# Reordering the five engine programs of a fused selective-scan, feed-forward and attention kernel

## The chip, the cores and the metric

The kernel runs on one core of one Trainium2 chip. The metric is the device time of one execution in microseconds (us). The matrix engine is called PE, the vector engine DVE, the scalar engine ACT, the GpSimd engine POOL, and SP is the engine whose queue issues the DMA transfers. The five engines run programs of their own and meet only in semaphores.

## The reference

Four sequences (batches) of 256 tokens pass through four residual steps. `x` is (4, 256, 256), the context is (4, 256, 128).

```
x = x + ssm(ctx, layernorm(x))        # in_proj, causal conv of 4 taps, silu -> u;  dt = softplus(...), B, C from u
                                      #   state = state * exp(dt*A) + (dt*u)*B   (16 states, 256 channels, 256 steps)
                                      #   y = sum_n state*C + D*u, times silu(layernorm(x))
x = x + ffn0(layernorm(x))            # rows rounded to 8 bits, ternary gate/up/down (1024 wide), silu(gate)*up,
                                      #   Walsh-Hadamard transform of 1024, rounded again, down projection
x = x + attn(layernorm(x), ctx)       # softmax of query times key of the context, applied across the 256 features
x = x + ffn1(x)                       # layernorm, rounded, ternary 256->1024, gelu, layernorm, rounded, 1024->256
```

## The kernel before

Everything lies in SBUF: 128 partitions hold either 128 channels (scan) or 128 tokens (feed-forward). A unit of work is a *task*, a small function such as `scan(b, s)`. The order of the tasks is written out by hand in five strings, `PE_ORDER`, `ACT_ORDER`, `DVE_ORDER`, `POOL_ORDER` and `SP_ORDER`; each engine walks its string and emits each task's waits and instructions. An engine works strictly in its own order, so a task that waits holds up everything behind it on that engine, also what could already run.

**Start.** The softmax matrices of the four batches (`sm_qk`, `sm_energy`, `sm_max`, `sm_exp`, `sm_norm`, `sm_turn`, `sm_copy`), the convolution (`conv`, L445; `silu_u`, L723), the B, C and dt rows (`xdbl`, `copy_xd`, `dt_rows`, `exp_dt`, then `one_plus` on POOL, `lost` on DVE L918, `ln_dt` on ACT L750, `residue` on POOL L1279, `softplus` on DVE L927, `dt_u` on DVE L934). `z_stats(b)` (L941 to L946) takes the row statistics of x, which `root_z` and `mean_z` turn into the scales of `silu_z`. B and C of a batch go through a small DRAM buffer (`store_bc`, L398) and return broadcast to all 128 partitions, four states at a time, into two slots each: `load_b` (L406) and `load_c` (L415). The five weight matrices of 1 MB (`load_weight`, L394) are made ternary on the chip: `weight_abs` and `weight_sign` (ACT), `weight_sums` and `weight_means` (PE), `weight_scales` and `weight_center` (DVE), `weight_round` (POOL).

**The scan.** A batch has 8 steps, four groups of four states times two halves of the channels. A step g is: `drive` on POOL (G = B * dt*u, L1288, three slots), `decay` on ACT (exp(dt*A) into HP, L771 and L773, two slots), `scan` on DVE (L1001, in place in HP), `read_out` on DVE (Z = C * HP, L1011, two slots), `pair` on POOL (adds halves of Z, L1298), `ysum` on PE (L481). Four slots tie them together:

```
L771  act.wait_ge(s_z, g - 1)            # decay g waits for read_out g-2
      pool.wait_ge(s_scan, g - NG + 1)   # drive g waits for scan g-3
      dve.wait_ge(s_pair, g - NZ + 1)    # read_out g waits for pair g-2
      sync.wait_ge(s_z, T * (n - NBC + 1))   # load_c n waits until slot n % 2 has been read out
```

**The rows.** Work on tokens goes in five parts: batches 0 to 2 are parts 0 to 2, and the two halves of batch 3 are parts 3 and 4. In a part: `gate_y` (DVE L1022), `turn_y`, `rows_x1`, `root`, `quant1` (DVE L1055 to L1071), `turn_q1`, `fix_q1` (L1079), then four tasks each of `gate_up` (PE L584), `gate_silu` (ACT L819) and `times_up` (DVE L1089), `stages` (POOL, for parts 3 and 4 DVE), `turn_x`, `copy_x`, `hadamard` (PE L608), `scales2`, `quant_y`, `quant2`, `turn_q2`, `down`, `rows_x2`, `attend`, `rows_x3`, `centre3`, `range3`, `fc` (L675), `gelu` (ACT L867), `hidden_stats`, `root4`, `centre4`, `turn_h`, `range4`, `project` (L701), `rows_out`, `store`. The row work of batch b lies between the scan steps of batch b+1; parts 3 and 4 have no scan to lie beside and form the tail.

## Time and profile before

| | us |
|---|---|
| median of 3 runs (lowest, highest) | 340.82 (339.84, 341.97) |
| the profiled execution, its own time | 340.7 |
| its span, first to last instruction | 338.9 |
| busy: PE, DVE, ACT, POOL | 251.3, 261.3, 204.9, 194.8 |
| mean granted PE clock, share of full speed | 0.899 |

The span is 1.8 us shorter than the execution's own time. A busy time is the sum over an engine's instructions; what is left of the span is idle, and the profile says for each idle stretch what ended it ("issue" where no releaser is visible). Page lines of grouped instructions give the mean duration of one instruction in ns.

### The profile page before, as it was taken

The page shows a single profiled execution, that of the slowest core. Times are in us where ns is not written, and L with a number is a line of the kernel's source. Part 1 is how long each engine was busy: PE and PEld are TensorE (multiplying, and loading weights), DVE is VectorE, ACT ScalarE, POOL GpSimd, SP SyncE. Part 2 cuts the span into 40 slices and gives each one's busy share as a digit, 9 for nine tenths or more (in the row PEclk, how much of TensorE's full clock was granted, in tenths as well). Part 3 has the DMA queues.
Part 4 walks back from the last instruction along what each step waited for, and adds up shares of the span by engine and source line. Part 5 has one row for each costly group of instructions (what it writes and reads, how often), then busy time and mean ns, then how long its engine had stood idle before and what let it go on. Part 6 is the DMA issues. An engine that isn't in the chain of part 4 may idle for free.

```text
span 338.9 us, 3866 instructions
## 1 busy us (share of the span) xinstructions
PE 251.3 (74%) x1052; PEld 168.0 (50%) x1052; DVE 261.3 (77%) x473; ACT 204.9 (60%) x377; POOL 194.8 (57%) x157
## 2 busy tenths in 40 slices
...
GB/s 152 297 345 187 89 311 70 124 0 1 3 120 69 0 0 187 17 148 85 77 0 131 0 119 146 126 0 1 0 102 103 0 2 0 0 31 3 15 3 31
DMA packets 9734, 26.21 MB, mean 77 GB/s; under 512 B 2024, under 2 KB 4208, under 8 KB 9072
## 3 DMA queue, kind: packets, MB, share of 16 engines
...
## 4 chain that ended last, share of the span: by engine, by line
PE 34%; issue 17%; DVE 16%; POOL 16%; DMA 9%; ACT 7%; SPq 1%; DVEq 0%; POOLq 0%; ACTq 0%
POOL G L1288 7%; DMA BS<-bc 5%; POOL PR L1298 5%; PE R L701 4%; PE R L584 4%; PE R L608 3%; PE R L445 3%; PE Y L481 3%; DVE Z L1011 3%; DVE HP L1001 2%; DMA bc<-XD 2%; DMA CS<-bc 2%; ACT HP L773 2%; PE R L498 1%; ACT SG L819 1%
## 5 line engine op out<-in xcount | busy, mean ns | idle before, releaser
L1288 POOL TENSOR_TENSOR G<-BS,DTU 128x1024 f32<-128x1024 f32 x32 | 74.9, 2352 | 11.5 <-DVE DTU L934 4.7
L1001 DVE TENSOR_TENSOR_SCAN HP<-HP,G 128x1024 f32<-128x1024 f32 x32 | 73.0, 2289 | 4.6 <-POOL G L1288 3.4
L1298 POOL TENSOR_TENSOR PR<-Z 128x512 f32<-128x512 f32 x32 | 41.2, 1294 | 23.7 <-DVE Z L1011 14.7
L773 ACT ACTIVATE HP<-DT,ANEG 128x255 f32<-128x255 f32 x128 | 53.0, 460 | 0.1
L481 PE MATMUL Y<-PR,EYE 128*128 128x256 f32 x128 | 40.7, 457 | 8.1 <-POOL PR L1298 8.1
L1011 DVE TENSOR_TENSOR Z<-CS,HP 128x1024 f32<-128x1024 f32 x32 | 38.5, 1215 | 1.9 <-issue 1.5
L481 PEld LDWEIGHTS Y<-PR,EYE 128*128 128x128 f32 x128 | 28.2, 232 | 18.3 <-POOL PR L1298 12.1
L1267 POOL TENSOR_TENSOR RS<-VE,MHALF 128x2 f32<-128x2 f32 (+1 forms) x15 | 10.1, 675 | 37.7 <-DVE VE L1035 36.3
L675 PE MATMUL R<-WFC,X3T 128*128 128x512 f32 x52 | 25.5, 612 | 6.8 <-ACT HG L867 4.9
L608 PE MATMUL R<-HAD,XTS 128*128 128x256 f32 x112 | 27.9, 404 | 1.4 <-ACT XTS L826 1.4
L701 PE MATMUL R<-WPR,HT 128*128 128x256 f32 x112 | 25.8, 383 | 3.1 <-DVE XO L1229 3.1
L608 PEld LDWEIGHTS R<-HAD,XTS 128*128 128x128 f32 x112 | 21.8, 200 | 6.2 <-ACT XTS L826 2.8
L819 ACT ACTIVATE SG<-R,GA 128x512 f32<-128x512 f32 x14 | 9.6, 687 | 24.3 <-PE R L584 24.3
L701 PEld LDWEIGHTS R<-WPR,HT 128*128 128x128 f32 x112 | 20.8, 190 | 7.0 <-DVE XO L1229 3.9
L1089 DVE TENSOR_TENSOR XM<-SG,R 128x512 f32<-128x512 f32 x14 | 9.6, 684 | 14.6 <-ACT SG L819 14.6
L771 ACT ACTIVATE HP<-ZERO 128x4 f32<-128x4 f32 x32 | 5.4, 169 | 22.0 <-DVE Z L1011 18.1
L867 ACT ACTIVATE HG<-R,S 128x512 f32<-128x512 f32 x13 | 8.9, 687 | 15.6 <-PE R L675 15.6
L1316 POOL TENSOR_TENSOR HA<-XM 128x512 f32<-128x512 f32 x12 | 15.0, 1272 | 5.3 <-DVE XM L1089 5.3
L675 PEld LDWEIGHTS R<-WFC,X3T 128*128 128x128 f32 x52 | 8.9, 189 | 17.8 <-ACT HG L867 8.8
L1253 POOL TENSOR_TENSOR ZRS<-ZVE,MHALF 128x2 f32<-128x2 f32 x4 | 3.3, 818 | 23.8 <-DVE ZVE L946 23.8
L584 PE MATMUL R<-WG,QT 128*128 128x512 bf16 x28 | 11.3, 494 | 6.9 <-ACT SG L819 3.9
L498 PE MATMUL R<-HT 128*128 128x256 f32 x16 | 6.2, 529 | 13.0 <-ACT HT L783 13.0
...
## 6 DMA issues: line engine op xcount, KB each, us to landing
...
```

What stands on the lines that cost most here:

```text
L481: mm = pe.matmul(Y[:, c, :], EYE[:, :], PR[:, g % 2, n, :], start=False, stop=(q == QUADS - 1 and n == 1), skip_group_check=True)
L584: mm = pe.matmul(bank_a(p, r), QT[:, t, k, :], w[:, k, i * 512:(i + 1) * 512], start=(k == 0), stop=(k == 1))
L608: mm = pe.matmul(bank_a(p, i)[:, m * 2 * P:(m + 1) * 2 * P], XTS[:, t, 4 * i + 2 * m + e, :], HAD[:, e, :], start=(e == 0), stop=(e == 1))
L675: mm = pe.matmul(bank_m(p, j % 2), X3T[:, t, k, :], WFC[:, k, i * 512:(i + 1) * 512], start=(k == 0), stop=(k == 1))
L701: mm = pe.matmul(bank_m(p, 0)[:, 0:D], HT[:, t, c, :], WPR[:, c, :], start=(c == 0), stop=(c == G8 - 1))
L773: i = act.activation(HP[:, g % 2, n, 1:L], DT[:, b % 2, c, 1:L], ACT.Exp, scale=ANEG[:, c, NQ * q + n:NQ * q + n + 1])
L819: act.activation(SG[:, n % 2, :], bank_a(p, 0), ACT.Silu, scale=GA[:, t:t + 1]).then_inc(s_sg, 1)
L1001: dve.tensor_tensor_scan(hh, hh, G[:, g % NG, :, :].rearrange("p n l -> p (n l)"), 0.0, ALU.mult, ALU.add).then_inc(s_scan, 1)
L1011: dve.tensor_tensor(Z[:, g % NZ, :, :], CS[:, n % NBC, :, :], HP[:, g % 2, :, :], ALU.mult)\
L1288: pool.tensor_tensor(G[:, g % NG, :, :], BS[:, n % NBC, :, :], DTU[:, b % 2, c, :].unsqueeze(1).to_broadcast([P, NQ, L]), ALU.mult).then_i ...
L1298: pool.tensor_tensor(PR[:, g % 2, :, :], Z[:, g % NZ, 0:2, :], Z[:, g % NZ, 2:4, :], ALU.add).then_inc(s_pair, 1)
L1316: pool.tensor_tensor(HA[:, t, 4 * i:4 * i + 4, :], XM[:, t, 0:4, :], XM[:, t, 4:8, :], op)\
```

## The change

Only the five strings differ. Each holds exactly the tasks that it held before (PE 194, DVE 209, POOL 130, ACT 173, SP 62); no task, wait, shape or buffer is different. The new strings take one line less, so each line number behind them is one lower in the changed kernel (L1001 becomes L1000).

The core of the diff: the head of SP's string, DVE's scans of batch 0, DVE's gates of batch 0, and POOL's tasks around `root 2 0`.

```diff
 SP_ORDER = """
-load_ctx 0, load_qk, load_ctx 2, load_ctx 1, load_eye, load_conv, load_small, load_weight 0, load_x 3,
-load_had, load_weight 2, load_ctx 3, load_weight 1, load_x 0, load_weight 3, load_x 1, store_bc 0, load_c 0 0,
-load_b 0 0, load_b 0 1, load_b 0 2, store_bc 1, load_b 0 3, load_x 2, load_c 0 1, load_weight 4, load_c 0 2,
...
-store_bc 3, load_b 3 1, load_c 2 3, load_c 3 0, load_b 3 0, store 0 1, load_c 3 1, load_b 3 2, load_c 3 3,
-load_b 3 3, load_c 3 2, store 1 0, store 2 0, store 1 1, store 2 1, store 3 0, store 4 1
+load_ctx 0, load_qk, load_ctx 1, load_conv, load_ctx 2, load_x 1, load_weight 1, load_small, load_eye,
+load_x 0, load_weight 2, store_bc 0, load_weight 0, load_b 0 0, load_c 0 0, load_b 0 1, load_ctx 3,
+load_weight 3, load_x 2, load_b 0 2, load_c 0 1, load_weight 4, load_b 0 3, load_c 0 2, load_c 0 3, load_x 3,
...
+load_c 2 2, store 0 1, load_b 3 0, load_c 3 0, load_b 3 1, load_c 2 3, load_c 3 1, store 0 0, load_b 3 2,
+load_b 3 3, load_c 3 2, load_c 3 3, store 1 1, store 1 0, store 2 0, store 3 0, store 2 1, store 4 1
...
 DVE_ORDER = """
-lost 0, softplus 0, sm_norm 2, dt_u 0, scan 0 0, scan 0 1, read_out 0 0, read_out 0 1, scan 0 2, scan 0 3,
...
-times_up 0 1, times_up 0 2, scan 1 0, times_up 0 3, scan 1 1, read_out 1 0, read_out 1 1, scales2 0 0,
...
+eye_bf16, sm_norm 2, softplus 0, dt_u 0, scan 0 0, read_out 0 0, scan 0 1, read_out 0 1, scan 0 2,
...
+scan 1 0, times_up 0 1, read_out 1 0, times_up 0 2, z_stats 2, z_stats 3, times_up 0 3, scan 1 1, read_out 1 1,
...
 PE_ORDER = """
-sm_turn 3, ysum 0 6, ysum 0 7, turn_y 0, weight_means 1, turn_q1 0, skip 1, gate_up 0 0, gate_up 0 1, xdbl 2,
...
+weight_means 2, ysum 0 6, ysum 0 7, turn_y 0, weight_means 1, conv 2, turn_q1 0, gate_up 0 0, gate_up 0 1,
```

On DVE, the first scans of batch 0 stand so in the kernel before (the scan is listed as SCALAR_TENSOR_TENSOR with HP and G, `read_out` as Z<-CS,HP; NMX is `sm_max 3`, ZST to ZVE `z_stats 2`, WMEAN `weight_scales 0`):

```order
L934 TENSOR_TENSOR DTU<-DT,U 128x512
L1001 SCALAR_TENSOR_TENSOR HP<-HP,G 128x1024 x2
L1011 TENSOR_TENSOR Z<-CS,HP 128x1024 x2
L1001 SCALAR_TENSOR_TENSOR HP<-HP,G 128x1024 x2
L950 TENSOR_REDUCE NMX<-R 128x2
L941 BN_STATS ZST<-X 128x6 x2
L944 BN_AGGR ZMV<-ZST 128x2 x2
L946 TENSOR_SCALAR ZVE<-ZMV 128x2
L1011 TENSOR_TENSOR Z<-CS,HP 128x1024
L967 TENSOR_SCALAR WMEAN<-R 128x3
```

and so in the changed one:

```order
L933 TENSOR_TENSOR DTU<-DT,U 128x512
L1000 SCALAR_TENSOR_TENSOR HP<-HP,G 128x1024
L1010 TENSOR_TENSOR Z<-CS,HP 128x1024
L1000 SCALAR_TENSOR_TENSOR HP<-HP,G 128x1024
L1010 TENSOR_TENSOR Z<-CS,HP 128x1024
L1000 SCALAR_TENSOR_TENSOR HP<-HP,G 128x1024
L1010 TENSOR_TENSOR Z<-CS,HP 128x1024
L1000 SCALAR_TENSOR_TENSOR HP<-HP,G 128x1024
L1010 TENSOR_TENSOR Z<-CS,HP 128x1024
L1000 SCALAR_TENSOR_TENSOR HP<-HP,G 128x1024
L1010 TENSOR_TENSOR Z<-CS,HP 128x1024
L966 TENSOR_SCALAR WMEAN<-R 128x3
```

Each of the first five scans is now followed by its read-out; `z_stats 2` has left this stretch and `sm_max 3` stands behind the weight scales.

On DVE, from `fix_q1 0` through the four `times_up 0` (XM<-SG,R), before:

```order
L1079 TENSOR_SCALAR QT<-R 128x512
L1089 TENSOR_TENSOR XM<-SG,R 128x512 x3
L1001 SCALAR_TENSOR_TENSOR HP<-HP,G 128x1024
L1089 TENSOR_TENSOR XM<-SG,R 128x512
L1001 SCALAR_TENSOR_TENSOR HP<-HP,G 128x1024
L1011 TENSOR_TENSOR Z<-CS,HP 128x1024 x2
```

and in the changed kernel:

```order
L1078 TENSOR_SCALAR QT<-R 128x512
L1088 TENSOR_TENSOR XM<-SG,R 128x512
L1000 SCALAR_TENSOR_TENSOR HP<-HP,G 128x1024
L1088 TENSOR_TENSOR XM<-SG,R 128x512
L1010 TENSOR_TENSOR Z<-CS,HP 128x1024
L1088 TENSOR_TENSOR XM<-SG,R 128x512
L940 BN_STATS ZST<-X 128x6 x2
L943 BN_AGGR ZMV<-ZST 128x2 x2
L945 TENSOR_SCALAR ZVE<-ZMV 128x2
L940 BN_STATS ZST<-X 128x6 x2
L943 BN_AGGR ZMV<-ZST 128x2 x2
L945 TENSOR_SCALAR ZVE<-ZMV 128x2
```

The first scan and read-out of batch 1 and the statistics of x for batches 2 and 3 now stand between the four `times_up`.

On POOL, around `root 2 0` (the RS row just ahead of PR in the first piece, and just ahead of HD<-HG in the second), before:

```order
L1288 TENSOR_TENSOR G<-BS,DTU 128x1024
L1267 TENSOR_TENSOR RS<-VE,MHALF 128x2
L1298 TENSOR_TENSOR PR<-Z 128x512
L1288 TENSOR_TENSOR G<-BS,DTU 128x1024 x2
L1298 TENSOR_TENSOR PR<-Z 128x512
L1288 TENSOR_TENSOR G<-BS,DTU 128x1024
L1345 TENSOR_SCALAR HD<-HG,NM 128x1024
```

and in the changed kernel:

```order
L1287 TENSOR_TENSOR G<-BS,DTU 128x1024 x3
L1297 TENSOR_TENSOR PR<-Z 128x512
L1266 TENSOR_TENSOR RS<-VE,MHALF 128x2
L1344 TENSOR_SCALAR HD<-HG,NM 128x1024
L1336 TENSOR_TENSOR RS<-VE,MHALF 128x1
L1297 TENSOR_TENSOR PR<-Z 128x512
L1287 TENSOR_TENSOR G<-BS,DTU 128x1024 x2
```

Three drives of batch 3 now come ahead of `root 2 0`, and what follows it is `centre4 1 0` (HD), which waits for `hidden_mean 1 0`, a DVE task that stands behind `quant1 2`.

## Rows read from the trace of the kernel before

**Rows 1.** Busy by engine in six stretches between landmarks of DVE's program.

```profile
33.80:78.10 44.30, 24.88 (x84) 18.05 (x84) 40.07 (x36) 36.95 (x64) 36.72 (x24) 0.74 0.33 114
78.10:101.20 23.10, 15.86 (x40) 6.63 (x40) 13.62 (x26) 12.34 (x22) 11.75 (x8) 0.68 0.17 44
101.20:154.70 53.50, 38.88 (x160) 25.89 (x160) 45.77 (x76) 36.72 (x70) 41.85 (x33) 0.90 0.21 71
154.70:216.20 61.50, 47.87 (x216) 32.99 (x216) 53.43 (x82) 37.80 (x77) 44.93 (x33) 0.94 0.26 82
216.20:279.50 63.30, 50.24 (x220) 33.21 (x220) 55.28 (x95) 34.32 (x63) 41.40 (x34) 0.89 0.12 36
279.50:338.90 59.40, 51.23 (x245) 35.09 (x244) 42.62 (x124) 23.15 (x36) 10.79 (x16) 1.00 0.03 12
```

The columns are: stretch and its length, then busy us (and instructions) of PE, PE's weight loads, DVE, ACT and POOL, the granted PE clock, the DMA share and GB/s.

**Rows 2.** The page's costliest groups: drive, scan, pair, read-out.

```profile
L1288 POOL TENSOR_TENSOR G<-BS,DTU 128x1024 f32<-128x1024 f32 x32 | 74.9, 2352 | 11.5 <-DVE DTU L934 4.7
L1001 DVE TENSOR_TENSOR_SCAN HP<-HP,G 128x1024 f32<-128x1024 f32 x32 | 73.0, 2289 | 4.6 <-POOL G L1288 3.4
L1298 POOL TENSOR_TENSOR PR<-Z 128x512 f32<-128x512 f32 x32 | 41.2, 1294 | 23.7 <-DVE Z L1011 14.7
L1011 DVE TENSOR_TENSOR Z<-CS,HP 128x1024 f32<-128x1024 f32 x32 | 38.5, 1215 | 1.9 <-issue 1.5
```

**Rows 3.** DVE's timeline, 24 to 30 us.

```profile
24.67 0.75 DVE L941 BATCH_NORM_STATS2 ZST<-X 128x6 f32<-128x256 f32 x2 [1.31 <-DMA X<-in_x]
...
28.42 0.69 DVE L927 TENSOR_TENSOR DT<-WB,RELU 128x512 f32<-128x512 f32 x1 [1.89 <-POOL RELU L1279]
```

**Rows 4.** POOL's timeline, 22 to 32 us.

```profile
25.93 1.16 POOL L1253 TENSOR_TENSOR ZRS<-ZVE,MHALF 128x2 f32<-128x2 f32 x1 [1.70 <-DVE ZVE L946]
...
31.36 2.34 POOL L1288 TENSOR_TENSOR G<-BS,DTU 128x1024 f32<-128x1024 f32 x1 [2.11 <-DMA BS<-bc]
```

**Rows 5.** ACT's timeline, 20 to 33 us.

```profile
21.82 0.65 ACT L746 ACTIVATE EB<-EB 128x512 f32<-128x512 f32 x1
...
29.41 1.28 ACT L773 ACT_TABLE_LOAD   x1
30.71 1.67 ACT L773 ACTIVATE HP<-DT,ANEG 128x255 f32<-128x255 f32 x4
```

**Rows 6.** The chain that ended last: the first store of B and C.

```profile
19.18 5.64 DMA bc<-XD
```

**Rows 7.** DVE's timeline, 41 to 56 us.

```profile
47.61 2.41 DVE L946 TENSOR_SCALAR ZVE<-ZMV 128x2 f32<-128x2 f32 x1
...
54.30 0.16 DVE L974 TENSOR_SCALAR WMEAN<-R 128x2 f32<-128x2 f32 x1 [1.65 <-PE R L519]
```

**Rows 8.** DVE's waits, 88.5 to 98.5 us (total, times, longest).

```profile
DVE XM L1089 <- ACT SG L819: 7.8, 3, 3.4
```

**Rows 9.** PE's timeline: a convolution at 12 us, and 78 to 88 us.

```profile
12.37 3.62 PE L445 MATMUL R<-CT,WCONV 128*128 128x256 f32 x16
...
79.75 3.25 PE L532 MATMUL R<-WFC,MEANS 128*128 128x512 f32 x4
...
87.65 1.91 PE L472 MATMUL Y<-U,DIAGD 128*128 128x256 f32 x4
```

**Rows 10.** Busy by engine while DVE does `quant1 0` and `quant1 2` (columns as in rows 1).

```profile
84.10:86.70 2.60, 0.00 (x0) 0.00 (x0) 2.50 (x10) 2.57 (x6) 0.00 (x0) 0.85 0.00 0
220.80:227.60 6.80, 3.32 (x8) 0.94 (x6) 6.70 (x10) 5.38 (x9) 6.02 (x3) 1.00 0.00 0
```

**Rows 11.** DVE's timeline, inside `quant1 2`.

```profile
224.86 2.18 DVE L1066 TENSOR_SCALAR GA<-AMC,WMEAN 128x2 f32<-128x2 f32 x1
```

**Rows 12.** POOL's timeline at the same time.

```profile
222.32 4.69 POOL L1288 TENSOR_TENSOR G<-BS,DTU 128x1024 f32<-128x1024 f32 x2
```

**Rows 13.** DVE's waits, 230.5 to 242.5 us.

```profile
DVE XM L1089 <- ACT SG L819: 3.8, 3, 1.8
```

**Rows 14.** DVE's timeline at 258 us.

```profile
257.86 2.35 DVE L1011 TENSOR_TENSOR Z<-CS,HP 128x1024 f32<-128x1024 f32 x2 [1.49 <-issue]
```

153 lines of the change are left out of this document (76 added, 77 removed).

## The prediction

> **What bounds the kernel now.** I read the busy times by stretch first, then the four groups of the scan on the page, then the timelines of DVE, POOL and ACT where DVE stands idle.
>
> The stretches run between landmarks of DVE's program: the first scan (33.8), `gate_y 0` (78.1), the end of `times_up 0 3` (101.2), `gate_y 1` (154.7), `gate_y 2` (216.2), `gate_y 3` (279.5) and the end [rows 1]. From the first scan to `gate_y 3` the kernel takes 245.7 us, and DVE is busy for 208.2 of them (40.07 + 13.62 + 45.77 + 53.43 + 55.28). The five strings hold the same tasks, so this work cannot shrink; what an order can win are DVE's idle 37.5 us, the time ahead of the first scan, and instructions that last longer than they need. The idle time lies unevenly: 4.2 us in the scan of batch 0, 9.5 around the gates of batch 0, 7.7, 8.1 and 8.0 in the other three. The tail of 59.4 us belongs to PE (51.2 busy).
>
> The scan sets a floor beside it. A step costs DVE 2.29 + 1.22 = 3.5 us and POOL 2.35 + 1.29 = 3.6 us [rows 2], so in the scan of batch 0, where DVE, ACT and POOL have 40.1, 37.0 and 36.7 us of work in 44.3 [rows 1], all three matter.
>
> **Part A: the start.** The order for DVE before is `z_stats 0`, `sm_max 2`, `z_stats 1`, `a_neg`, `lost 0`. `z_stats 1` waits 1.31 us for x [rows 3], which stands behind four weight matrices in SP's queue, and `lost 0` behind it starts at 25.8. On POOL `root_z 1` (25.93, 1.16 us) is ahead of `residue 0`, for which `softplus 0` waits at 28.42 [rows 3, 4]. The first store of B and C needs 5.64 us for 32 KB, with the weights ahead of it [rows 6], and the first drive waits for the broadcast until 31.36 [rows 4]. Now x 1 and x 0 and only two weights are ahead of the store, so the statistics of x are done while DVE would wait anyway, and `weight 0` goes out while the store lands. `lost 0` starts near 23.2. ACT then sets the pace: its exponential of dt ends at 22.5 [rows 5]; `sm_copy 1` and `sm_exp 2` take 1.4, a table load 1.3, `ln_dt 0` 0.6, a table load 1.3, `silu_u 1` 0.8, a table load 1.3 and the first four exponentials 1.7 (the load and the exponentials from [rows 5]; the small ones are estimates from their like, the 0.65 us for 512 columns in [rows 5]). That is 31.1 with a short wait for the copied zero column, against 33.8: **2.7 us**. With `dt_u 0` at 27.3 the broadcast, asked for some 4 us earlier, is just in time. Ends: 0 (the 1 MB ahead of the broadcast holds it as the weights do now) and 4.1 (POOL's drive could start at 27.3).
>
> **Part B: the scan of batch 0.** `z_stats 2` leaves it (3.4 us, 2.41 of them one tiny operation [rows 7]); the wait of 1.65 us of `weight_scales 1` for the sums [rows 7] goes, since `weight 4` is issued after drive 0 1 and no longer behind `load_b 0 3`; and scan, read-out, scan, read-out frees HP half a step sooner than scan, scan, read-out, read-out, so that `decay` has a whole step of 3.5 us for its 1.75. Best case: the stretch shrinks from 44.3 to the 37.0 us of ACT [rows 1], 7.3 less. Three engines that fill each other's slots do not pack perfectly; I take **5.3 us**, ends 0 and 7.3. The tight pairing itself costs 0.1 us a step, because a read-out directly behind its scan loses the overlap of two neighbouring instructions.
>
> **Part C: the gates of batch 0.** DVE waits 7.8 us in three pieces for `gate_silu` [rows 8]. One scan, one read-out and both remaining `z_stats` now stand between them. The scan stood there before (behind the third), so what is taken out of later stretches is the read-out (1.2) and `z_stats 3` (1.2): **2.4 us**. Against it, `conv 2` now stands ahead of `turn_q1 0`, and `skip 1` (1.91 us [rows 9]) behind the gates. PE runs here at 0.68 of full speed on average [rows 1]. A convolution takes 3.6 us at full clock [rows 9]; the gap of PE between `weight_means 1` (ends 83.0) and `turn_q1 0` (86.7) is 3.7 long. At half clock it would need some 6 to 7, 3 more than the gap, less the 1.9 of `skip`. Net cost between -1.9 and +1.5; I take 0. Ends of C: 0.9 and 4.3.
>
> **Part D: batches 1 and 2.** DVE keeps the same tasks, shuffled, and works 45.8 of 53.5 and 53.4 of 61.5 us [rows 1]. Scans are run one or two steps further ahead of the rows. I find no wait that goes and none that comes: 0, ends -4 and +4 (half the idle time of one batch either way).
>
> **Part E: batch 3.** Three things. First, `quant1 2` lasts 6.8 us where `quant1 0` lasts 2.6, with the same ten instructions; POOL is busy for 6.0 us of the one and 0 of the other [rows 10]. One operation on 128x2 elements takes 2.18 us and ends when POOL's drive ends (224.86 + 2.18 against 222.32 + 4.69 [rows 11, 12]). In the new order POOL has its drives behind it and stands at `centre4 1 0`, which waits for a DVE task behind `quant1 2`: 4.2 us go. Second, `read_out 3 4` waits 1.49 us [rows 14] for its broadcast, because `load_c 3 2` was queued behind `load_c 3 3`, which waits for a later read-out; the two are swapped. Third, 3.8 us of waits for `gate_silu` [rows 13] get scans and read-outs between them. Together 9.5. But then the rows of batch 2 are what is late: `stages 2 1` has `drive 3 6` ahead of it (2.35 us), and from `times_up 2 3` the chain through Hadamard, down projection and attention needs about 30 us of the 36.7 that remain to `gate_y 3` now. I take **6.0**, ends 0 and 9.5.
>
> **Part F: the tail.** PE does the same work; `turn_x 4` now precedes `hadamard 3`, and `stages 4 0` on DVE has moved ahead of a 1.7 us `range4` to be ready for it. 0, ends -1.5 and +1.5.
>
> **Allowance.** POOL's work is packed more densely, and what held `quant1 2` and the operation of [rows 7] can strike elsewhere. For this I add one drive's length less a little, 2.2 us, ends 0 and 20.
>
> A rule of the Trainium skill bears on this (page "SBUF — State Buffer", section "Who interferes with whom"): a DVE operation in a two-port mode, or with two inputs in SBUF, and a GpSimd operation exclude each other for a whole instruction, and the one that issues first wins. The trace agrees with its first half [rows 11, 12]. By its second half `softplus`, `lost` and `dt_u` are exposed as well, while scan and read-out, with one SBUF input each, are not. It speaks against a denser POOL, and what it would bring as the main effect is the last rival below.
>
> **Sum.** 340.7 - 2.7 - 5.3 - 2.4 - 0 - 6.0 - 0 + 2.2 = **326.5 us**. The profiled execution (340.7) stands at the median of the runs (340.82), so nothing is to be shifted.
>
> **The rivals.**
> - *Only the early gain stays.* The row chain of batch 2 sets `gate_y 3`, not DVE: parts A to C less the allowance, 340.7 - 10.4 + 2.2 = 332.5. For it: DVE's waits in the later batches are nearly all for other engines' row work [rows 13]. Against it: two of the three items of part E lie on DVE itself.
> - *The rows of batch 0 fall behind.* ACT now does `decay 2 0` and `decay 2 1` between `gelu 0 1` and `gelu 0 2`, two table loads and two decays, 2 x 1.28 + 2 x 1.84 = 6.2 us, and PE has `turn_y 1` behind `turn_h 0 0`, which needs all four gelus; with a cold `conv 2` (+1.5) and the same pattern once more behind it (4): 326.5 + 6.2 + 1.5 + 4 = 338. For it: the chain is long. Against it: at that time DVE has two scans queued ahead of `rows_x1 1`.
> - *POOL holds DVE.* DVE has dozens of small tensor_scalar operations beside the scans; each that meets a drive waits up to 2.2 us [rows 11], 1.2 on average. Some 15 more such meetings than now give 326.5 - 2.2 + 15 x 1.2 = 342; from 17 on the kernel is slower by more than 1%. I put this case at 346. For it: [rows 7, 10, 11]. Against it: POOL's total of work is the same, and its idle time falls by no more than the gain.
>
> **How the numbers follow.** Forecast 0.66, early gain only 0.17, rows fall behind 0.10, POOL holds DVE 0.07. About 1% (3.4 us) is what a measurement of this kernel tells from no change. Faster by more than that: nearly all of the first two and a third of the third, 0.84; within: 0.09; slower: 0.07. Range: the low end takes B, C and E at their best ends and no allowance (326.5 - 2.0 - 1.9 - 3.5 - 2.2 = 317); the high end is just short of the third case: 337.
>
> **What would show it.** In the profile after: the first scan near 31; `gate_y 0` near 70; a `quant1 2` of about 2.6 us; no "issue" wait ahead of `read_out 3 4`; under 5 us of waits of XM for `gate_silu` around the gates of batch 0; `gate_y 3` near 265, and 59 us behind it. The forecast fails if DVE's busy total rises from 261.3 by several us (the lock), or if `gate_y 1` to `gate_y 3` takes longer than now although DVE has less idle ahead of it.

## The result, and the profile after

The changed kernel takes 319.16 us, the median of 4 runs (318.04 to 322.02), against 340.87 us (339.84 to 341.97) for the kernel before in the same comparison: a ratio of 0.9375 with a 95% interval of 0.9305 to 0.9445. The forecast was 326.5 with a range of 317 to 337. The profiled execution took 319.74 us with a span of 317.9, so 21.0 us went out of the span where the forecast had 14.2.

The page of the changed kernel: busy times, and the groups that answer to [rows 2].

```profile
span 317.9 us, 3861 instructions
PE 245.2 (77%) x1048; PEld 166.8 (52%) x1052; DVE 256.0 (81%) x473; ACT 203.3 (64%) x376; POOL 194.2 (61%) x157
L1287 POOL TENSOR_TENSOR G<-BS,DTU 128x1024 f32<-128x1024 f32 x32 | 75.2, 2369 | 8.9 <-DVE DTU L933 8.9
L1000 DVE TENSOR_TENSOR_SCAN HP<-HP,G 128x1024 f32<-128x1024 f32 x32 | 72.8, 2287 | 3.4 <-ACT HP L772 3.4
L1297 POOL TENSOR_TENSOR PR<-Z 128x512 f32<-128x512 f32 x32 | 40.8, 1285 | 5.9 <-PE Y L480 3.8
L1010 DVE TENSOR_TENSOR Z<-CS,HP 128x1024 f32<-128x1024 f32 x32 | 38.6, 1214 | 0.9 <-POOL PR L1297 0.4
```

The operations of the scan last as long as before (2287 against 2289 ns, 1214 against 1215). POOL's wait ahead of the pairs falls from 23.7 to 5.9 us: read-outs now come in step with them. DVE's busy total fell by 5.3 us (261.3 to 256.0) with the same 473 instructions, so some of them last less long than before.

Busy time by stretch, between the landmarks of [rows 1] and with its columns (the gates end here with the last `times_up 0 3`, 87.0):

```profile
31.10:67.60 36.50, 24.96 (x77) 17.25 (x75) 34.73 (x31) 35.76 (x67) 34.16 (x21) 0.78 0.55 182
67.60:87.00 19.40, 13.26 (x47) 6.25 (x48) 16.22 (x38) 14.53 (x23) 15.28 (x10) 0.91 0.08 29
87.00:132.00 45.00, 33.88 (x148) 23.91 (x148) 39.27 (x60) 33.85 (x68) 36.18 (x29) 0.92 0.21 72
132.00:202.20 70.20, 55.02 (x235) 37.57 (x236) 59.25 (x96) 42.88 (x86) 49.30 (x39) 0.90 0.21 72
202.20:258.90 56.70, 46.17 (x219) 31.27 (x220) 51.77 (x94) 31.11 (x56) 40.59 (x32) 1.00 0.12 43
258.90:317.90 59.00, 50.81 (x243) 35.19 (x244) 43.08 (x124) 23.08 (x36) 10.81 (x16) 0.99 0.03 10
```

In the scan of batch 0 three engines are busy for 34 to 36 of 36.5 us. The start of each landmark's first instruction on DVE, by the timeline of each kernel:

| landmark | before | after | difference |
|---|---|---|---|
| first scan | 33.80 | 31.10 | -2.7 |
| `gate_y 0` | 78.10 | 67.56 | -10.5 |
| `times_up 0 3` | 100.52 | 86.35 | -14.2 |
| `gate_y 1` | 154.71 | 132.00 | -22.7 |
| `times_up 1 3` | 175.00 | 161.91 | -13.1 |
| `gate_y 2` | 216.25 | 202.20 | -14.1 |
| `gate_y 3` | 279.55 | 258.93 | -20.6 |
| end of the span | 338.92 | 317.95 | -21.0 |

`gate_y 1` is no fair landmark: 3.9 us of DVE's tasks that stood ahead of it (`hidden_mean 0 0` and `0 1`, `hidden_stats 0 2` and `0 3`, `range4 0 0`) now stand behind it. The rest of the lead of 22.7 us goes before `times_up 1 3`, which needs rows and not scans.

The start. On DVE's timeline of the changed kernel `lost 0` (RES) runs at 23.27 and the scan waits for ACT alone:

```profile
23.27 0.69 DVE L917 SCALAR_TENSOR_TENSOR RES<-WB,EB 128x512 f32<-128x512 f32 x1 [1.07 <-POOL WB L1273]
23.88 1.52 DVE L905 TENSOR_SCALAR DIAGD<-EYE,VEC 128x128 f32<-128x128 f32 x2
...
31.09 2.30 DVE L1000 TENSOR_TENSOR_SCAN HP<-HP,G 128x1024 f32<-128x1024 f32 x1 [3.42 <-ACT HP L772]
```

ACT's timeline beside it answers to [rows 5]; the chain of small operations and table loads has no hole left:

```profile
23.95 1.28 ACT L749 ACT_TABLE_LOAD   x1
25.25 0.63 ACT L749 ACTIVATE WB<-WB 128x512 f32<-128x512 f32 x1
25.89 1.28 ACT L722 ACT_TABLE_LOAD   x1
27.19 0.84 ACT L722 ACTIVATE U<-R,VEC 128x256 f32<-128x256 f32 x2
27.92 0.18 ACT L770 ACTIVATE HP<-ZERO 128x4 f32<-128x4 f32 x1
28.10 1.28 ACT L772 ACT_TABLE_LOAD   x1
29.39 1.67 ACT L772 ACTIVATE HP<-DT,ANEG 128x255 f32<-128x255 f32 x4
```

The gates of batch 0. DVE's waits from 67.5 to 87 us, answering to [rows 8], are a third of the 7.8 us of before:

```profile
DVE XM L1088 <- ACT SG L818: 2.6, 3, 1.9
```

PE's timeline, answering to [rows 9]: the mean of the weights (L531) and then `conv 2` (L444), and only 0.54 us of idle time ahead of `turn_q1 0` (L567).

```profile
68.79 1.88 PE L531 MATMUL R<-WFC,MEANS 128*128 128x512 f32 x4
70.51 3.62 PE L444 MATMUL R<-CT,WCONV 128*128 128x256 f32 x16
74.67 0.66 PE L567 MATMUL R<-EYE,XN 128*128 128x128 f32 x4 [0.54 <-DVE XN L1068]
```

Batch 3. DVE's timeline inside `quant1 2`, answering to [rows 11]: it lasts 2.64 us in all, and its tensor_scalar on 128x2 takes 0.21 us where it took 2.18.

```profile
210.17 0.72 DVE L1054 TENSOR_SCALAR XN<-X,MV,RS 128x256 f32<-128x256 f32 x2
...
211.93 0.21 DVE L1065 TENSOR_SCALAR GA<-AMC,WMEAN 128x2 f32<-128x2 f32 x1
```

POOL's timeline at the same time, answering to [rows 12]: it stands still for 3.42 us, waiting for a DVE task that comes behind `quant1 2`.

```profile
209.15 0.70 POOL L1266 TENSOR_TENSOR RS<-VE,MHALF 128x2 f32<-128x2 f32 x1 [0.85 <-DVE VE L1034]
213.26 1.12 POOL L1344 TENSOR_SCALAR HD<-HG,NM 128x1024 f32<-128x1024 f32 x1 [3.42 <-DVE VE L1202]
```

### The profile page after: what moved, and what is told of

Its sections match the earlier page's. It is cut to its first block, busy times and chain, and to the rows that moved or that the text cites. A ratio compares the mean times of both kernels' runs of the same rounds, so it can differ in the third digit from the quotient of the medians.

```text
span 317.9 us, 3861 instructions
## 1 busy us (share of the span) xinstructions
PE 245.2 (77%) x1048; PEld 166.8 (52%) x1052; DVE 256.0 (81%) x473; ACT 203.3 (64%) x376; POOL 194.2 (61%) x157
## 4 chain that ended last, share of the span: by engine, by line
PE 35%; DVE 23%; issue 15%; POOL 14%; ACT 7%; DMA 4%; SPq 1%; DVEq 0%; POOLq 0%; ACTq 0%
PE R L700 6%; PE R L607 6%; DVE HP L1000 6%; POOL G L1287 5%; POOL PR L1297 4%; PE Y L480 3%; DVE Z L1010 3%; DMA BS<-bc 3%; PE R L674 3%; PE R L444 2%; PE R L583 2%; DVE XM L1088 2%; PE R L688 2%; ACT SG L818 1%; PE R L597 1%
## 5 line engine op out<-in xcount | busy, mean ns | idle before, releaser
L1000 DVE TENSOR_TENSOR_SCAN HP<-HP,G 128x1024 f32<-128x1024 f32 x32 | 72.8, 2287 | 3.4 <-ACT HP L772 3.4
L480 PE MATMUL Y<-PR,EYE 128*128 128x256 f32 x128 | 38.8, 446 | 7.0 <-POOL PR L1297 7.0
L1010 DVE TENSOR_TENSOR Z<-CS,HP 128x1024 f32<-128x1024 f32 x32 | 38.6, 1214 | 0.9 <-POOL PR L1297 0.4
L480 PEld LDWEIGHTS Y<-PR,EYE 128*128 128x128 f32 x128 | 27.5, 224 | 16.7 <-POOL PR L1297 11.7
L674 PE MATMUL R<-WFC,X3T 128*128 128x512 f32 x52 | 27.8, 661 | 10.3 <-ACT HG L866 7.4
L1266 POOL TENSOR_TENSOR RS<-VE,MHALF 128x2 f32<-128x2 f32 (+1 forms) x15 | 10.1, 674 | 40.4 <-DVE VE L1034 36.2
L700 PE MATMUL R<-WPR,HT 128*128 128x256 f32 x112 | 27.4, 401 | 1.3 <-ACT HT L876 0.7
L700 PEld LDWEIGHTS R<-WPR,HT 128*128 128x128 f32 x112 | 22.1, 200 | 5.7 <-ACT HT L876 1.5
L674 PEld LDWEIGHTS R<-WFC,X3T 128*128 128x128 f32 x52 | 9.6, 202 | 22.1 <-ACT HG L866 11.5
L832 ACT ACTIVATE XM<-R,ROUNDC,QS 128x512 f32<-128x512 f32 x14 | 10.1, 773 | 13.5 <-DVE QS L1130 13.4
L1336 POOL TENSOR_TENSOR RS<-VE,MHALF 128x1 f32<-128x1 f32 x8 | 4.4, 553 | 19.5 <-DVE VE L1202 19.5
L444 PE MATMUL R<-CT,WCONV 128*128 128x256 f32 x64 | 14.7, 382 | 0.7 <-ACT RELU L742 0.7
L583 PE MATMUL R<-WG,QT 128*128 128x512 bf16 x24 | 8.0, 402 | 7.7 <-ACT SG L818 5.5
## 6 DMA issues: line engine op xcount, KB each, us to landing
X<-in_x SPq DMA_DIRECT2D x4, 256.0 KB, 5.9
```

The lines of the kernel that those rows point to most:

```text
L444: mm = pe.matmul(PB[:, c * L:(c + 1) * L], WCONV[:, k, c * P:(c + 1) * P], CT[:, b, k:k + L], start=(k == 0), stop=(k == TAPS - 1))
L480: mm = pe.matmul(Y[:, c, :], EYE[:, :], PR[:, g % 2, n, :], start=False, stop=(q == QUADS - 1 and n == 1), skip_group_check=True)
L674: mm = pe.matmul(bank_m(p, j % 2), X3T[:, t, k, :], WFC[:, k, i * 512:(i + 1) * 512], start=(k == 0), stop=(k == 1))
L700: mm = pe.matmul(bank_m(p, 0)[:, 0:D], HT[:, t, c, :], WPR[:, c, :], start=(c == 0), stop=(c == G8 - 1))
L1000: dve.tensor_tensor_scan(hh, hh, G[:, g % NG, :, :].rearrange("p n l -> p (n l)"), 0.0, ALU.mult, ALU.add).then_inc(s_scan, 1)
L1010: dve.tensor_tensor(Z[:, g % NZ, :, :], CS[:, n % NBC, :, :], HP[:, g % 2, :, :], ALU.mult)\
```

## The experiments

My theory: the savings are made at the places that the prediction names and stay to the end. The rivals: later stretches take an early saving back; and each part has a cause other than the one that I gave. In the runs below the kernel before had medians of 340.46, 339.5 and 340.21 us. Each profile is of one execution. Two kernels with the same orders up to `gate_y 2`, the changed one and the one with the new order up to there, reach `gate_y 1` at 131.99 and 133.24 and `gate_y 2` at 202.20 and 200.99: a difference of about 1 us between two profiles behind the gates of batch 0 can't be told from none. The four runs of the changed kernel span 4 us.

### Where along the program the gain is made

Four kernels join the two orders at a landmark of DVE, with the strings of the other engines cut at the matching task. First, the new order up to `gate_y 0` and the old one behind it, and the new order up to `times_up 0 3`. The cut of the first on DVE, against the changed kernel:

```diff
-weight_center 2, gate_y 0, softplus 1, rows_x1 0, weight_center 1, quant1 0, dt_u 1, fix_q1 0, times_up 0 0,
-scan 1 0, times_up 0 1, read_out 1 0, times_up 0 2, z_stats 2, z_stats 3, times_up 0 3, scan 1 1, read_out 1 1,
+weight_center 2, gate_y 0, z_stats 2, softplus 1, rows_x1 0, weight_center 1, quant1 0, dt_u 1, fix_q1 0,
+times_up 0 0, times_up 0 1, times_up 0 2, scan 1 0, times_up 0 3, scan 1 1, read_out 1 0, read_out 1 1,
```

> On each engine the new order up to gate_y 0 of DVE (all that had started by then), then the tasks that remain in the old order. Theory (time won early stays won, because everything behind gate_y 0 shifts with it): gate_y 0 near 67.6 as in the changed kernel and the end 10.5 us earlier than before, 330.4 us. Rival (the later stretches take it back, since the row work and the second scan were waiting for something else): gate_y 0 near 67.6, but the end at 336 to 341 us.

> The new order up to the end of times_up 0 3 (87 us in the changed kernel), then the old order. Theory: the 14.2 us by which times_up 0 3 was earlier stay, and the read-out and z_stats 3 that are done by then add up to 2.5: 324 to 327 us. Rival (the gates' gain comes from a warmer PE clock that the old rest does not need, and is given back in the wait for the next row task): as new_to_gate0, 330 us.

Measured: 330.44 us, ratio 0.973 (0.9676 to 0.9784), and 327.77 us, 0.965 (0.960 to 0.970). Of the 10.1 us won at `gate_y 0` (67.97) in the first 8.5 are there at the end of the span (330.4), and the second, which had won 14 at the gates, ends 14.4 earlier (324.5). The profile of the first is its slowest run and that of the second its fastest; by the medians they win 10.0 and 12.7 us, so the second lies just outside the 324 to 327 that I expected. The first has a flaw of its own making: at the cut `conv 2` stands ahead of `turn_y 0` on PE, and `rows_x1 0` (71.87) is 2.8 us later than in the changed kernel. Nearly all of an early saving is kept.

Next, the new order up to `gate_y 2`, and the reverse, the old order up to `gate_y 2` and the new one behind it. The cut of the first on DVE, against the changed kernel:

```diff
-range3 1 0, gate_y 2, range3 1 1, scan 3 1, read_out 3 1, rows_x1 2, hidden_stats 1 0, hidden_stats 1 1,
-quant1 2, hidden_mean 1 0, hidden_stats 1 2, fix_q1 2, scan 3 2, scan 3 3, times_up 2 0, read_out 3 2,
+range3 1 0, gate_y 2, range3 1 1, rows_x1 2, quant1 2, scan 3 1, fix_q1 2, hidden_stats 1 0, hidden_stats 1 1,
+read_out 3 1, hidden_mean 1 0, hidden_stats 1 2, hidden_stats 1 3, times_up 2 0, times_up 2 1, hidden_mean 1 1,
```

> The new order up to gate_y 2, then the old one for batch 3 and the tail. Theory (batch 3 gives 6.5 us by itself): gate_y 2 near 202.2, stretch from gate_y 2 to gate_y 3 near 63 us as before, quant1 2 again held by POOL; 325.7 us. Rival (batch 3 was only faster because more scans were already done): 319 to 321 us.

> The old order up to gate_y 2, the new one for batch 3 and the tail. Theory: gate_y 2 to gate_y 3 takes near 57 us, quant1 2 lasts 2.6 us, and the end is 6.5 us earlier than before, 334.4 us. Rival (the gain of batch 3 needs the state that the new order leaves at gate_y 2): no change, 340 to 341 us.

Measured: 323.86 us, 0.9529 (0.9476 to 0.9582), span 321.2, and from `gate_y 2` to `gate_y 3` 60.8 us (56.7 in the changed kernel, 63.3 before); its `quant1 2` lasts 5.60 us, held as expected, though less than the 6.8 of the kernel before. The reverse gave runs of 334.59 and 335.03 us, near my expectation of 334.4, but also of 340.15 and 340.38 us, near the rival's; no ratio can be given, and by its times alone it settles nothing. Its profile is that of the fastest run and shows 58.3 us between those two landmarks, a `quant1 2` of 2.63 us and a span of 332.8. Between the landmarks the new order of batch 3 is worth 4 us by the one profile and 5 by the other, a little below the 6.6 of the full change. At the end only the first run shows it: its ratio of 0.9529 against the 0.9375 of the full change, with intervals that don't overlap.

### The scan of batch 0

The changed kernel with the scans and read-outs of batch 0 in pairs, as before:

```diff
-eye_bf16, sm_norm 2, softplus 0, dt_u 0, scan 0 0, read_out 0 0, scan 0 1, read_out 0 1, scan 0 2,
-read_out 0 2, scan 0 3, read_out 0 3, scan 0 4, read_out 0 4, weight_scales 0, weight_scales 1, sm_max 3,
-scan 0 5, read_out 0 5, scan 0 6, read_out 0 6, sm_norm 3, lost 1, weight_center 0, scan 0 7, read_out 0 7,
+eye_bf16, sm_norm 2, softplus 0, dt_u 0, scan 0 0, scan 0 1, read_out 0 0, read_out 0 1, scan 0 2, scan 0 3,
+read_out 0 2, read_out 0 3, scan 0 4, read_out 0 4, weight_scales 0, weight_scales 1, sm_max 3, scan 0 5,
+scan 0 6, read_out 0 5, read_out 0 6, sm_norm 3, lost 1, weight_center 0, scan 0 7, read_out 0 7,
```

> The changed kernel, with scans and read-outs of batch 0 again in pairs on DVE (scan 0 0, scan 0 1, read_out 0 0, read_out 0 1, and so for 0 2/0 3 and 0 5/0 6). Theory (pairing each scan with its read-out is a good part of part B's 7.8 us, because decay gets a whole step): scan 0 2 and scan 0 4 wait some 0.8 us each for decay, gate_y 0 two to four us later than 67.6, the end at 321 to 323 us. Rival (the pairing gives nothing, part B is made of the vanished waits for weights and of z_stats 2): gate_y 0 within 0.5 us of 67.6, 319 us.

Measured: 325.0 us, 0.9563 (0.9515 to 0.9611). `gate_y 0` comes at 74.09, 6.5 us later than in the changed kernel, and the end of the span is 6.6 later. DVE's timeline of this kernel, the waits over 1 us behind the first scan:

```profile
42.85 2.30 DVE L1000 TENSOR_TENSOR_SCAN HP<-HP,G 128x1024 f32<-128x1024 f32 x1 [2.00 <-ACT HP L772]
...
71.88 2.29 DVE L991 SCALAR_TENSOR_TENSOR WPR<-R,WPR 128x2048 f32<-128x2048 f32 x1 [4.72 <-PE R L537]
```

`scan 0 3` waits 2.0 us for its decay (`scan 0 2` and `scan 0 4` wait 0.8 each), and the delay is passed on. ACT's timeline and PE's show how, ahead of that last wait:

```profile
64.36 2.00 ACT L808 ACTIVATE WPR<-WPR,NROUND 128x2048 f32<-128x2048 f32 x1 [2.35 <-POOL WPR L1304]
```

```profile
66.46 5.38 PE L537 MATMUL R<-WPR,MEANS 128*128 128x256 f32 x16 [2.91 <-ACT WPR L808]
```

POOL's pairs wait for late read-outs (one of them 2.80 us), so its `weight_round 4` starts at 61.81 instead of 57.35; `weight_sign 4` on ACT waits for it, PE stands idle for 2.91 us, and the mean then takes 5.38 us where it takes 3.69 in the changed kernel, because PE is granted 0.70 of full speed from 66.4 to 72.0 us. `weight_center 2` waits for that mean for 4.72 us. So the pairing is worth 6.5 us in the new orders, more than the 2 to 4 that I had expected; 1.7 of them are the slower PE.

The converse, the same pairing in the kernel before (`read_out 0 2` and `0 3` thereby also pass `sm_max 3` and `z_stats 2`):

```diff
-lost 0, softplus 0, sm_norm 2, dt_u 0, scan 0 0, scan 0 1, read_out 0 0, read_out 0 1, scan 0 2, scan 0 3,
-sm_max 3, z_stats 2, read_out 0 2, weight_scales 0, read_out 0 3, weight_scales 1, scan 0 4, read_out 0 4,
+lost 0, softplus 0, sm_norm 2, dt_u 0, scan 0 0, read_out 0 0, scan 0 1, read_out 0 1, scan 0 2, read_out 0 2,
+scan 0 3, read_out 0 3, sm_max 3, z_stats 2, weight_scales 0, weight_scales 1, scan 0 4, read_out 0 4,
```

> The kernel before, with one part of the change alone: each scan of batch 0 on DVE directly followed by its read-out. Theory (the pairing by itself is worth what unpairing cost the changed kernel, 6.5 us): gate_y 0 near 72, 334 us. Rival (pairing needs the new orders of SP, ACT and POOL around it, since B and C of the second group come late in the old SP order): gate_y 0 at 76 to 79, 338 to 342 us.

Measured: 342.59 us, 1.0074 (1.0045 to 1.0103): slower by under 1%, and clear of the noise. `gate_y 0` is 2.3 us later than before. DVE's timeline of this kernel, `read_out 0 2`:

```profile
48.30 1.22 DVE L1011 TENSOR_TENSOR Z<-CS,HP 128x1024 f32<-128x1024 f32 x1 [5.03 <-DMA CS<-bc]
```

It waits 5 us for its C, because in the old order of SP `load_c 0 1` stands behind `load_b 0 3`, which waits for a drive. So the pairing meets the old order of the broadcasts; that the new one is all it needs is argued, since the two were not put into the kernel before together.

### The order of SP

The changed kernel, with x 1 and x 0 behind the weights and more weights ahead of the first store:

```diff
-load_ctx 0, load_qk, load_ctx 1, load_conv, load_ctx 2, load_x 1, load_weight 1, load_small, load_eye,
-load_x 0, load_weight 2, store_bc 0, load_weight 0, load_b 0 0, load_c 0 0, load_b 0 1, load_ctx 3,
-load_weight 3, load_x 2, load_b 0 2, load_c 0 1, load_weight 4, load_b 0 3, load_c 0 2, load_c 0 3, load_x 3,
...
+load_ctx 0, load_qk, load_ctx 1, load_conv, load_ctx 2, load_weight 1, load_small, load_eye, load_weight 2,
+load_weight 0, load_weight 3, load_ctx 3, load_x 0, load_x 1, store_bc 0, load_b 0 0, load_c 0 0, load_b 0 1,
+load_x 2, load_b 0 2, load_c 0 1, load_weight 4, load_b 0 3, load_c 0 2, load_c 0 3, load_x 3, store_bc 1,
...
```

> The changed kernel, with weights 0 and 3 and ctx 3 ahead of the first store of B and C again, and x 0 and x 1 behind the weights. Theory (the head of SP's queue is what moved the first scan): the store takes over 5 us, the first scan starts at 33.5 to 34.5 instead of 31.1, and the end is 2.5 to 3 us later, 322 us. Rival (the first scan's 2.7 us came from the new DVE and POOL orders, or are absorbed by ACT, which is full in the scan of batch 0): the end within 1 us of 319.

Measured: 322.86 us, 0.9521 (0.9461 to 0.958). The first scan starts at 32.50, 1.4 us later, where I had expected 2.4 to 3.4; `gate_y 0` is 2.4 later and the end of the span 3.1, as expected. The cause is not the store, as I had thought: it takes some 3.5 us, and the first drive waits for `dt_u 0` and not for the broadcast. What comes late is x (a transfer from 11.06 on that takes 9.92 us), and with it `z_stats` and `lost 0` (25.58 instead of 23.27). This part of the order of the transfers is worth half of part A directly and about 3 us over all.

The whole new string of SP in the kernel before, nothing else:

```diff
-load_ctx 0, load_qk, load_ctx 2, load_ctx 1, load_eye, load_conv, load_small, load_weight 0, load_x 3,
-load_had, load_weight 2, load_ctx 3, load_weight 1, load_x 0, load_weight 3, load_x 1, store_bc 0, load_c 0 0,
...
+load_ctx 0, load_qk, load_ctx 1, load_conv, load_ctx 2, load_x 1, load_weight 1, load_small, load_eye,
+load_x 0, load_weight 2, store_bc 0, load_weight 0, load_b 0 0, load_c 0 0, load_b 0 1, load_ctx 3,
...
```

> The kernel before, with the new SP order alone. Theory (SP's head moves the first scan, and weight 4 and load_c 0 1 earlier take away waits in the scan of batch 0): first scan 1.5 to 2.7 us earlier, gate_y 0 about 4 us earlier, 336 to 338 us. Rival (the loads were never what the old orders waited for, bar the first broadcast): 339.5 us or more.

Measured: 354.45 us, 1.0407 (1.0359 to 1.0455): 4% slower, which neither theory had. DVE's timeline of this kernel shows the first loss: the unit matrix now comes behind weight 1, and in the old order of DVE its cast stands ahead of `sm_max`.

```profile
15.33 0.23 DVE L900 CAST EYEB<-EYE 128x128 bf16<-128x128 f32 x1 [5.76 <-DMA EYE<-in_eye]
```

Everything behind it slips, the first store of B and C is issued at 23.1 instead of 19.2, and the first scan starts at 36.60 (33.80 before). `gate_y 0` has nearly made that up (78.63), but `gate_y 1` is 5.5 and `gate_y 2` 15.4 us late. SP's list of waits in this kernel:

```profile
SPq L413 <- DVE Z L1011: 101.0, 10, 16.6
SPq L404 <- POOL G L1288: 97.7, 10, 20.7
```

SP stands behind drives and read-outs whose places it does not match: `store_bc 2` is issued at 113.8 where it was 98.0, behind a `load_b 1 3` that waits for POOL, and `store_bc 3` at 196.9 instead of 183.3. How much of the 15 us each of these costs is not separated. The opposite, the whole old string of SP in the changed kernel, wasn't tried.

### The gates of batch 0

The changed kernel with the DVE work taken out from between the gates:

```diff
-scan 1 0, times_up 0 1, read_out 1 0, times_up 0 2, z_stats 2, z_stats 3, times_up 0 3, scan 1 1, read_out 1 1,
+times_up 0 1, times_up 0 2, times_up 0 3, scan 1 0, read_out 1 0, z_stats 2, z_stats 3, scan 1 1, read_out 1 1,
```

> The changed kernel, with scan 1 0, read_out 1 0, z_stats 2 and z_stats 3 moved behind times_up 0 3 on DVE. Theory (part C: DVE work in the waits for gate_silu is won one to one): the four times_up end at nearly the same time as in the changed kernel or up to 1 us earlier, and the moved 5.9 us of work come behind them: the end 4 to 5 us later, 323 to 324 us. Rival (the row chain of batch 0 sets what follows, DVE has slack): within 1.5 us of 319.

Measured: 320.48 us, 0.9427 (0.936 to 0.9495), span 318.7. `times_up 0 3` starts 1.6 us earlier (84.73) and `gate_y 2` 0.8 later. The list of DVE's waits, 67.5 to 87 us:

```profile
DVE XM L1088 <- ACT SG L818: 6.5, 4, 1.9
```

DVE waits 6.5 us there instead of 2.6, and the kernel ends 0.8 later, which neither the profiles nor the intervals tell from no change. I had expected 4 to 5 us. Work put into these waits is not won one to one; that the chain of the rows sets what follows is what the rival said, and the run agrees with it.

The changed kernel with `conv 2` further ahead on PE:

```diff
-weight_sums 0, weight_sums 1, dt_rows 1, ysum 0 3, ysum 0 4, weight_means 0, sm_turn 3, ysum 0 5,
-weight_means 2, ysum 0 6, ysum 0 7, turn_y 0, weight_means 1, conv 2, turn_q1 0, gate_up 0 0, gate_up 0 1,
+weight_sums 0, weight_sums 1, dt_rows 1, ysum 0 3, ysum 0 4, weight_means 0, conv 2, sm_turn 3, ysum 0 5,
+weight_means 2, ysum 0 6, ysum 0 7, turn_y 0, weight_means 1, turn_q1 0, gate_up 0 0, gate_up 0 1, gate_up 0 2,
```

> The changed kernel, with conv 2 on PE moved from behind weight_means 1 to behind weight_means 0, some 12 us earlier. Theory (conv 2 fills PE's gap ahead of turn_q1 0 and keeps its clock at full speed through the gates): PE is idle for about 5 us ahead of turn_q1 0, the granted clock of 68 to 87 us falls from 0.91 towards 0.7, times_up 0 3 comes 1 to 2.5 us later relative to gate_y 0, and the end at 320.5 to 322 us. Rival (the gates were faster only because skip 1 left them): the stretch from gate_y 0 to times_up 0 3 as long as in the changed kernel, 319 us.

Measured: 321.7 us, 0.9451 (0.9403 to 0.950). PE's timeline, and busy time by engine from `gate_y 0` to `times_up 0 3`, in this kernel:

```profile
70.98 1.88 PE L531 MATMUL R<-WFC,MEANS 128*128 128x512 f32 x4
76.86 1.12 PE L567 MATMUL R<-EYE,XN 128*128 128x128 f32 x4 [4.00 <-DVE XN L1068]
```

```profile
69.75:90.02 20.27, 12.03 (x31) 3.89 (x32) 15.83 (x37) 12.26 (x21) 13.19 (x9) 0.66 0.07 26
```

The same stretch in the changed kernel, and in the kernel before:

```profile
67.56:86.35 18.79, 13.26 (x47) 6.25 (x48) 15.61 (x36) 13.92 (x22) 14.67 (x10) 0.91 0.08 31
```

```profile
78.10:100.50 22.40, 15.86 (x40) 6.63 (x40) 12.92 (x24) 11.64 (x22) 11.74 (x8) 0.67 0.13 43
```

And from `turn_q1 0` on, in this kernel and in the changed one:

```profile
76.80:90.02 13.22, 9.65 (x23) 2.82 (x24) 9.24 (x20) 5.91 (x9) 11.93 (x7) 0.55 0.10 40
```

```profile
74.60:86.35 11.75, 7.43 (x23) 2.16 (x24) 9.04 (x19) 7.07 (x10) 10.85 (x7) 0.85 0.12 45
```

Behind 4.00 us of idle time PE is granted 0.55 of full speed, near the 1.2 GHz level: the turn of the rows takes 1.12 us instead of 0.66. With `conv 2` in the gap it is granted 0.85, and the same gates take 1.5 us less. `turn_q1 0` starts 7.1 us behind `gate_y 0` in both, so the whole difference arises behind the gap. `gate_y 0` itself is 2.2 us later in this kernel, which comes from ahead of the stretch; at the end of the span the two differ by 1.0 us, too little to tell.

### Batch 3

The changed kernel with two drives of POOL behind `root 2 0` instead of ahead of it:

```diff
-pair 2 7, drive 3 1, drive 3 2, drive 3 3, pair 3 0, root 2 0, centre4 1 0, root4 1 0, pair 3 1, drive 3 4,
+pair 2 7, drive 3 1, pair 3 0, root 2 0, drive 3 2, drive 3 3, centre4 1 0, root4 1 0, pair 3 1, drive 3 4,
```

> The changed kernel, with drive 3 2 and drive 3 3 behind root 2 0 on POOL, as before. Theory (POOL's drives hold the small operations of quant1 2): quant1 2 lasts 5.5 to 6.9 us instead of 2.6 and the end is 3 to 4 us later, 322 to 323 us. Rival (quant1 2 is held, but the rows of batch 2 have slack): quant1 2 as long, the end within 1 us of 319. Second rival (no lock: quant1 2 stays at 2.6).

Measured: 323.34 us, 0.9516 (0.9477 to 0.9554), span 322.2. DVE's and POOL's timelines of this kernel at `quant1 2`:

```profile
208.92 4.48 DVE L1054 TENSOR_SCALAR XN<-X,MV,RS 128x256 f32<-128x256 f32 x2
```

```profile
208.56 4.68 POOL L1287 TENSOR_TENSOR G<-BS,DTU 128x1024 f32<-128x1024 f32 x2
```

The two tensor_scalar operations of 128x256 that take 0.72 us in the changed kernel take 4.48, and end at 213.40, just behind the drives (213.24). `quant1 2` lasts 6.39 us instead of 2.64, and the end is 4.3 us later. Nothing else was moved, so this is the term that the prediction read from [rows 10 to 12]; the time is clear of the changed kernel's (intervals up to 0.9445 there, from 0.9477 here).

### An attempt to do better

In the changed kernel `quant1 1` stands behind `range4 0 0`, `hidden_mean 0 1` and `rows_out 0 0`. Here it stands ahead of them, with `turn_q1 1` and `gate_up 1 0` ahead of `project 0 1` on PE. Much later `scales2 2 1` also moves ahead of `scan 3 6`, which the cut doesn't show:

```diff
-scan 2 1, hidden_mean 0 0, hidden_stats 0 2, rows_x1 1, hidden_stats 0 3, read_out 2 0, read_out 2 1,
-range4 0 0, hidden_mean 0 1, rows_out 0 0, quant1 1, fix_q1 1, range4 0 1, times_up 1 0, times_up 1 1,
+scan 2 1, hidden_mean 0 0, hidden_stats 0 2, rows_x1 1, hidden_stats 0 3, read_out 2 0, read_out 2 1, quant1 1,
+range4 0 0, hidden_mean 0 1, fix_q1 1, rows_out 0 0, range4 0 1, times_up 1 0, times_up 1 1, times_up 1 2,
```

> The changed kernel, with quant1 1 ahead of range4 0 0 and rows_out 0 0 (fix_q1 1 behind hidden_mean 0 1), turn_q1 1 and gate_up 1 0 ahead of project 0 1 on PE, and scales2 2 1 ahead of scan 3 6. Theory (the row chain sets batches 1 and 2, so what starts the rows of batch 1 earlier is won): times_up 1 3 some 2 us earlier, 316.5 to 317.5 us. Rival (POOL's pairs hold quant1 1 and the second projection now runs into the gates): 319 us or more.

Measured: 322.26 us, 0.9454 (0.9399 to 0.9509): not better than the change, and not clearly worse. DVE's and POOL's timelines of this kernel:

```profile
144.65 2.63 DVE L1054 TENSOR_SCALAR XN<-X,MV,RS 128x256 f32<-128x256 f32 x2 [0.50 <-POOL RS L1266]
```

```profile
144.58 2.55 POOL L1297 TENSOR_TENSOR PR<-Z 128x512 f32<-128x512 f32 x2
```

`quant1 1` starts 4.1 us earlier but meets two pairs on POOL and lasts 4.54 us instead of 2.64, and `times_up 1 3` is 1.8 us later than in the changed kernel. It is the same effect as in batch 3, this time against me.

## Why the prediction was right, and where its sizes were off

The direction and the range held, and so did the two named places of the largest savings. The sum came out 6.8 us short, and B (2.5), the allowance (2.2) and C (1.2) make 5.9 of it. The terms, each measured between the landmarks of the table:

| part | forecast | measured |
|---|---|---|
| A, start | -2.7 | -2.7 |
| B, scan of batch 0 | -5.3 | -7.8 |
| C, gates of batch 0 | -2.4 | -3.6 |
| D, batches 1 and 2 | 0 | +0.1 |
| E, batch 3 | -6.0 | -6.6 |
| F, tail | 0 | -0.4 |
| allowance | +2.2 | 0 |

**A was right by its own steps.** `lost 0` at 23.3 (forecast 23.2), first decays done at 31.1 (31.1), the bound on ACT. The runs add that 1.4 of it hangs on x standing early in SP's queue. In that run too the first scan waits for ACT and not for the store.

**B was mis-sized**, and it is the largest miss, 2.5 us. The step that failed was "the stretch shrinks from 44.3 to the 37.0 us of ACT" as the best case: the real stretch is 36.5 us long, because ACT's 37.0 us of work was no floor (it does 35.8 there now; other tasks can lie outside the landmarks), and "three engines that fill each other's slots do not pack perfectly" took 2 us off for which the rows had no evidence. They pack to within 0.7 us of the busiest. The mechanism, HP free half a step sooner, was right: pairs cost 6.5 us. What I missed is how far a late step carries, over POOL's pairs and its rounding to a wait of 4.72 us for the mean of a weight. That the pairing by itself, in the old orders, is a loss of 0.7% stood in no sentence of the prediction. The wait of `weight_scales 1` that it took as gone went from 1.65 to 0.54 us. The new strings of ACT and POOL as such were tried in no run.

**C had nearly the right size by a wrong reason.** I counted the read-out and `z_stats 3` put into the waits as won. Putting all that work behind the gates again moves the end by 0.8 us, and the gates even pass 1.6 us sooner. What was shown to count is what I had set to zero, `conv 2` in PE's gap: I took it to be a cost at half clock ("some 6 to 7"), and it ran in 3.62 us right behind `weight_means 1`, itself at full clock (1.88 us against 3.25 in [rows 9]), and kept the clock up for the gates, 1.5 us. Another 1.5 of the 3.6 us lie ahead of the gap: from `gate_y 0` to `turn_q1 0` it is 8.64 us before and 7.12 now, since in the kernel before DVE waits for the slow `weight_means 1`:

```profile
83.04 1.23 DVE L992 SCALAR_TENSOR_TENSOR WFC<-R,WFC 128x1024 f32<-128x1024 f32 x1 [1.00 <-PE R L532]
```

`conv 2` has no part in that, for `weight_means 1` takes 1.88 us in the kernel with `conv 2` further ahead too. PE had stood idle for 3.36 us at 75.93 in the kernel before, waiting for a pair, and for 0.16 at 66.33 in the changed one; that this is why one runs slow and the other fast is argued from the other gaps. `skip 1`, which left the stretch, explains little. In the kernel with the new order up to `gate_y 0` it still stands ahead of the gates:

```profile
78.38 1.91 PE L472 MATMUL Y<-U,DIAGD 128*128 128x256 f32 x4
80.09 0.73 PE L584 MATMUL R<-WG,QT 128*128 128x512 bf16 x2
```

and from `turn_q1 0` (77.47) to `times_up 0 3` (89.03) that kernel needs 11.56 us, where the changed one needs 11.68.

**D was right** at `gate_y 2`, where the lead is 14.1 us as at the end of the gates; inside it the lead swings from 22.7 to 13.1. The kernel with the new order up to the gates and the old one behind them reaches `gate_y 2` at 202.09, the changed one at 202.20, so the new orders of batches 1 and 2 gave nothing.

**E was right in its causes and near in its size.** `quant1 2` at 2.64 us is shown (putting the drives back costs 4.3), no wait stands ahead of `read_out 3 4` any more, and the waits for `gate_silu`, 3.8 us in [rows 13], are in DVE's list of waits from 202 to 259 us of the changed kernel:

```profile
DVE XM L1088 <- ACT SG L818: 1.1, 2, 0.8
```

Together these are 4.2 + 1.5 + 2.7 = 8.4 us; 1.8 of them are not seen in the stretch, as I had said that something else would be late. The place that I had named for it is on POOL's timeline of the changed kernel, behind `drive 3 6`:

```profile
229.29 2.50 POOL L1315 TENSOR_TENSOR HA<-XM 128x512 f32<-128x512 f32 x2
```

`stages 2 1` ends 7.8 us after the start of `times_up 2 3`, where it was 6.0 in the kernel before. That these 1.8 us are the missing ones was not tried. PE's granted clock there also rose, from 0.89 [rows 1] to 1.00; what that gave was not separated.

**The allowance was wrong in sign, and right in its mechanism.** DVE's busy time fell by 5.3 us, but that is a balance. Summed by line over both profiles, some 10 us of lengthened operations went: the quantisers 5.3 (4.2 of them in `quant1 2`), the tiny operation of [rows 7] 2.2 (0.17 us at 84.73 now), a scaling of 128x256 for the softmax (L958) 2.2, one `softplus` 0.7. And 5.4 came new in other places: `quant2` (L1138) 2.4, the small VE of the row statistics (L1034) 2.0, `diag_d` (L905) 1.0. The largest of them, on DVE's timeline of the changed kernel:

```profile
236.40 2.57 DVE L1138 TENSOR_SCALAR HA<-XM 128x1024 bf16<-128x1024 f32 x1
```

The same operation takes 0.69 us at 244.92; here one of POOL's drives runs from 236.07 for 2.34 us. So what held `quant1 2` did strike elsewhere, as the prediction feared, and what the allowance left out is that other meetings than that of `quant1 2` would also go away.

By the rule of the Trainium skill (page "SBUF — State Buffer", section "Who interferes with whom") a DVE operation with one input in SBUF, outside the two-port modes, is not exposed. Scan and read-out have one; the trace agrees, with means of 2287 and 1214 ns beside a busy POOL.

**The rivals.** "Only the early gain stays" fell: with the new order up to the gates the end keeps 12.7 us by the medians, and batch 3 adds its own. "The rows of batch 0 fall behind" fell in size: its pattern is there (`turn_y 1` behind `turn_h 0 0`), but the wait that it makes ahead of `rows_x1 1` is 0.67 us. "POOL holds DVE" fell as the total, though it came back at single places of the changed kernel and of three variants.
